# Layer 1 attention with value columns stationary, probabilities normalised before the product, and the mask added by TensorE

**Trace summary.** One profiled execution on the slowest core, in us unless ns is written; L12 is line 12 of the kernel. 1 busy time (PEld: TensorE's weight loads), 2 busy tenths in 40 slices (PEclk: granted clock), 3 DMA queues, 4 the chain that ended last, 5 costly groups with the idle time before them and its releaser, 6 DMA issues. The chain is left out here.

```text
span 2268.1 us, 35263 instructions
## 1 busy us (share of the span) xinstructions
PE 1985.7 (88%) x12082; PEld 1640.5 (72%) x12082; DVE 1604.8 (71%) x4031; ACT 766.1 (34%) x1899; POOL 534.1 (24%) x828
## 2 busy tenths in 40 slices
PE   5849999999989899999968879898989898989897
PEld 4637878887878788787845547777777777777776
DVE  4556858585878768686865557777777777777786
ACT  2304334252434343434422223333333232323332
POOL 0012223131222222222213222222222222222222
PEclk9758879695989888888978979999999999999999
DMA  4000000000000000000030000000000000000000
GB/s 133 0 0 1 1 0 0 0 0 0 0 0 0 0 0 0 0 0 0 0 137 0 0 1 1 1 0 0 0 0 0 0 0 0 0 0 0 0 0 19
DMA packets 13534, 16.97 MB, mean 7 GB/s; under 512 B 5256, under 2 KB 11408, under 8 KB 13088
## 3 DMA queue, kind: packets, MB, share of 16 engines
q1 hardware_dynamic: 12512, 16.01, 2.2%
q10 hardware_dynamic: 960, 0.33, 0.1%
HBM read 15.29 MB, written 1.05 MB: 7 GB/s over the span
## 5 line engine op out<-in xcount | busy, mean ns | idle before, releaser
L1106 POOL TENSOR_TENSOR kk<-kk,edge 128x128 f32<-128x128 f32 x448 | 198.2, 442 | 692.9 <-PE bank L1212 689.8
L1212 PE MATMUL bank<-qp,kk 128*128 128x128 f32 x1792 | 291.7, 288 | 59.2 <-DVE qp L1057 58.9
L1212 PEld LDWEIGHTS bank<-qp,kk 128*128 128x128 f32 x1792 | 239.3, 190 | 124.0 <-DVE qp L1057 107.3
L1711 ACT ACTIVATE sc<-bank,nmax 128x256 f32<-128x256 f32 (+1 forms) x512 | 180.2, 419 | 416.9 <-DVE nmax L1589 416.9
L1051 DVE COPY_PREDICATED pT<-level,bank 128x256 f32<-128x256 uint32 x448 | 233.0, 520 | 94.6 <-PE bank L1212 87.9
L1057 DVE TENSOR_TENSOR qp<-qp,edge 64x128 f32<-64x128 f32 x896 | 274.3, 306 | 6.1
L1139 ACT ACTIVATE hm<-bank,b 128x256 f32<-128x256 f32 x256 | 121.1, 473 | 379.0 <-PE bank L1180 377.8
L1824 PEld LDWEIGHTS bank<-vv,probT 128*128 128x128 f32 x1536 | 213.2, 211 | 44.4 <-ACT probT L1696 35.7
L1824 PE MATMUL bank<-vv,probT 128*128 128x33 f32 x1536 | 215.2, 288 | 23.1 <-ACT probT L1696 22.4
L1396 POOL TENSOR_TENSOR k3T<-k3T,tk 64x512 f32<-64x512 f32 x66 | 84.0, 1273 | 329.7 <-DVE tk L1376 329.7
L1180 PE MATMUL bank<-xnT,w 128*128 128x256 f32 x512 | 153.1, 381 | 0.0
(11 more groups left out here) (341 smaller groups left out, 3707.7 us busy)
## 6 DMA issues: line engine op xcount, KB each, us to landing
w<-in_W SPq DMA_DIRECT2D x2, 2048.0 KB
wqkvg<-in_W_qkvg SPq DMA_DIRECT2D x1, 2048.0 KB
out_x<-x SPq DMA_DIRECT2D x1, 1024.0 KB, 5.1
level<-in_c_level SPq DMA_DIRECT2D x1, 896.0 KB
selk<-in_w_selk SPq DMA_DIRECT2D x1, 768.0 KB, 5.0
wink<-in_w_wink SPq DMA_DIRECT2D x1, 768.0 KB, 6.6
wdq<-in_w_dq SPq DMA_DIRECT2D x1, 576.0 KB, 5.4
up<-in_up2T SPq DMA_DIRECT2D x1, 512.0 KB, 4.0
```

Of the source, the lines that this page charges most:

```text
L1106: pool.tensor_tensor(k, k, two[:, :, 1:2].broadcast_to([P, S // (2 * h), h]), ALU.mult).then_inc(sem("keyed"), 1)
L1212: mm = pe.matmul(ps[:, t * P:(t + 1) * P], kk[:, s, t * P:(t + 1) * P], q, start=True, stop=True)
L1711: ins = act.activation(sc[:, i % 3, h * kn:(h + 1) * kn], ps[:, h * kn:(h + 1) * kn], ACT.Exp, bias=nmax[:, i % 3, h:h + 1])
```

**Old kernel.**

- time, median of 3 (lowest, highest): 2250.56 us (2250.52, 2263.45)
- the profiled execution's own time, and its span: 2270.01 us, 2268.1 us
- busy, whole span: TensorE, VectorE, ScalarE, GpSimd: 88%, 71%, 34%, 24%
- layer 1's mask additions (L1588, VectorE, 192): 100.1 us busy, 521 ns each
- layer 1's row maxima (L1589, VectorE, 192): 132.7 us busy, 691 ns each
- GpSimd addition of 64 x 512 (L1396, qT, 66): 83.3 us busy, 1263 ns each
- turning the probabilities (L1805, TensorE, 832 passes): 143.8 us busy, 297 ns each

**Reference program.**

```python
a1 = _attn(q, k1, v1, causal=True)     # keys from a shared latent
a2 = _attn(q, ks, vs, causal=False)    # 32 selected tokens
a3 = _attn(q, kw, vw, causal=True)     # the tokens themselves
g = gate[:, :, None, None, None]       # softmax((x @ w_gate).mean(axis=1)): three numbers per batch
out = g[:, 0] * a1 + g[:, 1] * a2 + g[:, 2] * a3
out = out.transpose(0, 2, 1, 3).reshape(B, T, N_HEAD * V_HEAD)
return out @ w_proj
# _attn: softmax(mask(q k^T / sqrt(d))) v
```

**Patch.**

- The value product is turned round. Before, 128 x 128 turned probabilities were stationary and 33 columns moved (32 values and a column of ones for the row sum). Now a head's 128 x 32 values are stationary and 128 probability columns move; the result lies by head and column, already turned, with the four heads at four offsets of 32 partitions. All three branches add into one accumulator per group.
- Row sums come from the exponential's accumulator (from a VectorE reduction for the selected tokens). VectorE takes the reciprocal, and GpSimd multiplies the whole tile of probabilities by it. This is a further stage, so values follow scores by four steps instead of three.
- The gates scale the values as ScalarE copies them; the next batch's gates are computed inside the batch before.
- VectorE's scaling of outputs, GpSimd's two additions and TensorE's turning of outputs go.
- VectorE's mask addition goes. A bfloat16 product of the identity and the mask opens each masked bank, and the scores add to it.

```diff
-                                link(dve.tensor_tensor(diag, diag, bc(cst["negmask"][:], hn), ALU.add))
...
+                            diag = ps[:].rearrange("p (h k) -> p h k", h=hn)[:, :, t * P:(t + 1) * P]
+                            pe.matmul(diag, ident_b[:], bc(negmask_b[:], hn), start=True, stop=False, skip_group_check=True)
...
+                def weights(dve, link, u):
+                    n, k, hn = u % RS, UNITS[u][1], heads_of(u)
+                    dve.wait_ge(sem("prob"), u + 1)
+                    if k == 2:
+                        link(dve.tensor_reduce(rsum[:, n, 0:hn], sc[:, n, 0:S].rearrange("p (n k) -> p n k", k=KEEP), X, ALU.add))
...
+                    dve.reciprocal(rr[:, n, 0:hn], rsum[:, n, 0:hn]).then_inc(sem("weights"), 1)
+                def weigh(pool, u):
+                    n, hn, wide = u % RS, heads_of(u), width_of(u)
+                    pool.wait_ge(sem("weights"), u + 1)
+                    p = sc[:, n, 0:wide].rearrange("p (h k) -> p h k", h=hn)
+                    pool.tensor_tensor(p, p, rr[:, n, 0:hn].unsqueeze(2).broadcast_to([P, hn, wide // hn]), ALU.mult).then_inc(sem("weighted"), 1)
...
-                                ins = act.activation(sc[:, i % 3, h * kn:(h + 1) * kn], ps[:, h * kn:(h + 1) * kn], ACT.Exp, bias=nmax[:, i % 3, h:h + 1])
+                                ins = act.activation(sc[:, i % RS, h * kn:(h + 1) * kn], ps[:, h * kn:(h + 1) * kn], ACT.Exp, bias=nmax[:, i % RS, h:h + 1],
+                                                     accum_out=rsum[:, i % RS, h:h + 1])
...
-                            for n in range(4):
-                                hh, j = (n, 0) if t == 0 else (h + n // 2, n % 2)
-                                mm = pe.matmul(outs(t)[:, 2 * k, hh, :], pT[:, u % 2, n * P:(n + 1) * P], vv[:, k, j, g * HG + hh, :], start=j == 0, stop=j == t)
+                        elif t == 0:
+                            for n in range(HG):
+                                mm = pe.matmul(o[n * VH:(n + 1) * VH, 0:P], vv[:, k, 0, g * HG + n, :], pT[:, u % 2, n * P:(n + 1) * P],
+                                               start=u % NG == 0, stop=False, skip_group_check=True)
+                        else:
+                            for j in range(T):
+                                for n in range(2):
+                                    hh, b = h + n, n * T + j
+                                    mm = pe.matmul(o[hh * VH:(hh + 1) * VH, P:S], vv[:, k, j, g * HG + hh, :], pT[:, u % 2, b * P:(b + 1) * P],
+                                                   start=False, stop=last and j == T - 1, skip_group_check=True)
...
-                    def turn_outputs(g, ps):
-                        pe.wait_ge(sem("summed"), (g + 1) * T)
-                        for t in range(T):
-                            mm = pe.transpose(ps[:, t * P:(t + 1) * P], ot[:, g % 2, t, :], ident[:])
```

More of the change, by code:

```diff
@@ L145, in program @@
         ident_b = sb("ident_b", [P, P], BF16)
+        negmask_b = sb("negmask_b", [P, P], BF16)
         ones = sb("ones", [P, P])
@@ L385, in _ @@
                     dve.wait_ge(s_load12, 16 * len(loads12))
+                    dve.tensor_copy(negmask_b[:], cst["negmask"][:])
                     dve.tensor_copy(spread_b[:], spread_f[:]).then_inc(sem("loaded"), 1)
@@ L1290, in lsb @@
                     return lx.enter_context(nc.sbuf_tensor(name, shape, dt))
-                NV = VH + 1
                 cc = lsb("cc", [P, T, P])
@@ L1299, in layer1 @@
                 gate = lsb("gate", [P, 4, 3])
+                gate_now = lsb("gate_now", [P, 3])
                 gsum = lsb("gsum", [P, 1])
@@ L1313, in layer1 @@
                 t2 = lsb("t2", [ROPE, NH, KEEP])
[L1314 to L1318, removed]
+                vv = lsb("vv", [P, 2, T, NH, VH])
+                v2 = lsb("vsel", [P, G1, HG, VH])
+                RS = 4
+                sc = lsb("sc", [P, RS, 512])
+                nmax = lsb("nmax1", [P, RS, T * HG])
+                rsum = lsb("rsum1", [P, RS, T * HG])
+                rr = lsb("rr", [P, RS, T * HG])
                 pT = lsb("probT1", [P, 2, 512])
-                rr = lsb("rr", [P, 3, HG])
-                oo = lsb("oo", [P, T, 3, HG, VH])
-                ot = lsb("ot", [P, 2, T, HG * VH])
                 otT = lsb("otT", [P, G1, S])
@@ L1334, in layer1 @@
                 NU = len(UNITS)
-                LAST = NU + 4
+                LAST = NU + 5
+                BRANCH = (0, 2, 1)
                 PIECES = [("k", 0), ("k", 2), ("q", 0), ("q", 2)]
@@ L1342, in layer1 @@
                 VALUES = [(0, 0), (0, 1), (1, 0), (1, 1)]
-                MERGE_AT = {g * NG + d: (g, t) for g in range(G1) for t, d in ((0, 8), (1, 10))}
-                TURN_AT = {g * NG + 13: g for g in range(G1 - 1)}
+                EVACUATE_AT = {g * NG + NG + 4: g for g in range(G1 - 1)}
                 LARGEST_AT = {19: 0, 20: 1, 22: 2, 24: 3}
                 F_AT = {13: 0, 14: 1}
-                A_NORM, A_TOKENS, A_UNITS, A_SMALL, A_ROOTS, A_LATENTS, A_PLACES, A_SHARED = 13, 17, 18, 19, 20, 23, 27, NU
+                A_NORM, A_TOKENS, A_UNITS, A_SMALL, A_ROOTS, A_LATENTS, A_GATE, A_PLACES, A_SHARED = 13, 17, 18, 19, 20, 23, 25, 28, NU
                 def piece_of(i):
@@ L1354, in piece_of, with out_ps, heads_of, width_of @@
                     return g * NPC + BESIDE.index(k) if g < G1 and k in BESIDE else None
-                def outs(t):
-                    return bank[7 * t][:, 0:3 * HG * NV].rearrange("p (a h v) -> p a h v", a=3, h=HG)
+                def out_ps(g):
+                    return bank[7 * (g % 2)][:, 0:S]
+                def heads_of(u):
+                    g, k, t, h = UNITS[u]
+                    return T * HG if k == 2 else HG if t == 0 else 2
+                def width_of(u):
+                    return S if UNITS[u][1] == 2 else 512
                 def bc(a, n):
@@ L1491, in places_pe, with gate_pe @@
                     mm.then_inc(sem("places_ps"), 1)
[L1493 to L1505, removed]
+                def gate_pe(pe):
+                    for t in range(T):
+                        mm = pe.matmul(SPARE[:, S:S + 3], ones[:], lat[:, t, QL + KVL:NS], start=t == 0, stop=t == T - 1)
+                    mm.then_inc(sem("gate_ps"), 1)
@@ new lines, in gate_shift, with gate_exp @@
+                def gate_shift(dve, link):
+                    dve.wait_ge(sem("gate_ps"), 1)
+                    link(dve.tensor_scalar(gate[:, 0, :], SPARE[:, S:S + 3], 1.0 / S, None, ALU.mult))
+                    link(dve.tensor_reduce(gsum[:], gate[:, 0, :], X, ALU.max, negate=True))
+                    dve.tensor_scalar(gate[:, 1, :], gate[:, 0, :], gsum[:], None, ALU.add).then_inc(sem("gate_in"), 1)
+                def gate_exp(act):
+                    act.wait_ge(sem("gate_in"), 1)
+                    act.activation(gate[:, 2, :], gate[:, 1, :], ACT.Exp).then_inc(sem("gate_exp"), 1)
@@ new lines, in gate_scale @@
+                def gate_scale(dve, link):
+                    dve.wait_ge(sem("gate_exp"), 1)
+                    link(dve.tensor_reduce(gsum[:], gate[:, 2, :], X, ALU.add))
+                    link(dve.reciprocal(gsum[:], gsum[:]))
+                    link(dve.tensor_scalar(gate[:, 3, :], gate[:, 2, :], gsum[:], None, ALU.mult))
+                def weights(dve, link, u):
[3 more added lines that the diff above has]
+                        link(dve.tensor_reduce(rsum[:, n, 0:hn], sc[:, n, 0:S].rearrange("p (n k) -> p n k", k=KEEP), X, ALU.add))
+                    if u >= RS:
+                        dve.wait_ge(sem("weighted"), u - RS + 1)
+                    dve.reciprocal(rr[:, n, 0:hn], rsum[:, n, 0:hn]).then_inc(sem("weights"), 1)
@@ L1516, in _ @@
                         shared_keys(dve, link)
+                        gate_shift(dve, link)
                         for n in range(KEEP // 8):
@@ L1523, in _ @@
                         select(dve, link)
+                        gate_scale(dve, link)
                         link.wait()
@@ L1534, in _ @@
                         link(pool.memset(k1T[ROPE:QL, :], 0.0))
-                        link(pool.memset(vv[:, :, :, :, VH:NV], 1.0))
                         root_mean_squares(pool)
                         link(pool.memset(v2[:], 0.0))
-                        for h in range(HG):
-                            link(pool.memset(v2[h * KEEP:(h + 1) * KEEP, :, h, VH:NV], 1.0))
                         latent_keys(pool, link)
@@ L1550, in _ @@
                         latents_T(act)
+                        gate_exp(act)
                     @block.tensor
@@ L1557, in _ @@
                         latents_pe(pe)
+                        pe.wait_ge(sem("latT"), 1)
+                        gate_pe(pe)
                         for i in range(NPC):
@@ L1563, in _ @@
                             project(pe, 0, i)
+                        pe.wait_ge(sem("gate_in"), 1)
                         places_pe(pe)
@@ L1569, in _ @@
```

(112 more changed lines are left out.)

**After the run.** Faster: a run takes 5.1% less time than it did.

The changed kernel took 2136.89 us (median of 4, 2135.9 to 2143.58) against 2250.54 us before: ratio 0.9492, 95% interval 0.9458 to 0.9527. That is 114 us less, where 32 us less had been forecast with a range of 2165 to 2265 us. The profiled execution took 2143.58 us.

A forecast was written before the change was run, and what follows sets the result against it. TensorE was taken to bound layer 1. Its work rising about 8 us, less 40 us over eight batches from VectorE's late stretch and the batch boundaries, made about 32 us less: 2218 us, range 2165 to 2265 us.

The forecast's parts named there:

- the clock falls where TensorE idles: Layer 1, a batch's end and start: TensorE idles and its clock falls, 25 passes at 0.61 of the clock against 63.
- eight turned value passes take 0.70 us: Layer 1's value product on TensorE: about 0.70 us per unit instead of 0.81 us, 192 units saving some 20 us.
- The mask product's 35 us: Masked banks on TensorE: 192 added bfloat16 products, 250 ns each wide and 150 ns narrow, cost 35 us.
- VectorE's relief: Late in each batch: VectorE loses mask and scaling, gains reciprocals and sums; its shorter late stretch saves perhaps 2 us per batch.
- VectorE as second to TensorE: Layer 1: TensorE bounds, and VectorE is the second engine, close to full only late in a batch.
- The edges: Batch boundaries: gates and output steps leave, a GpSimd multiply of about 1.3 us enters; some 3 us per batch saved net.

**Why the prediction missed the size.**

**The main cause is TensorE's clock, which the prediction left out of its sum.** Seven batches of layer 1 ran 228.6 us at half clock (1.2 instead of 2.4 GHz) before the change and 58.0 us after it, worth up to 85 of the 110 us that they lost; over all executions the clock loss, the span times the share of the clock not granted, fell from 207 to 123 us, up to 84 of the 114 us. The prediction said that the clock falls where TensorE idles, at the edges of a batch, and then added TensorE's work at full clock, so that the clock stood at nothing in its sum. Where the clock falls it had mostly right: of the 16 stretches at half clock that begin in the seven batches of the old kernel, 13 begin just behind waits of TensorE of 0.87 us or more, and three, 14 us together, behind none longer than 0.2 us. What failed is to put nothing for what comes after the fall: the old value passes, with 33 moving columns behind a 128-column weight load, keep the clock low while TensorE has work.

It was shown in the changed kernel itself: with one head's values replaced by those of all four as the stationary tile it took 2177.4 us, and with 33 instead of 128 columns moving in the same passes it took 2223.3 us, for less work and nearly the same idle time (56 against 52 us), with 167.6 instead of 54.6 us at half clock. At each batch's end the clock fell in both, behind waits of 2.0 and 1.6 us; it stayed at half for 6.8 us with 128 columns moving and for 23.9 us or more with 33. With the mask moved alone, a fall of the clock also stands in the trace right behind such passes with no gap before it.

The Trainium skill's page "TensorE: Matmul & The Clock Gate", Part 1, says that the clock has these two levels and that activity, not a boost, releases the throttle; the trace agrees on the levels: its clock records hold 1.0 and 0.5 of full clock and nothing else. The Trainium skill's rule in that page's section "HAM oscillation" speaks of idle gaps alone; by that rule the run with 33 columns, whose waits were the same, would not have slowed, and the measurement decides.

**The step that eight turned value passes take 0.70 us was too high.** They take 0.35 us with four heads side by side and 0.56 us with two: 61 us saved at full clock, where 20 us were forecast. The price had been read from layer 3, which packs two 64-column heads and includes its edges. The Trainium skill's "TensorEngine Tiling (Array Packing)", section "When to Use Tiling", names this very case: swap the operands when the moving dimension is 32, for four tiles. Here four offsets measured 44 ns a pass against 111 ns in one tile: four tiles, but 2.5 times as quick. Yet packing the heads side by side, 77 us of TensorE's work by the same spacing (64 x 0.54 + 128 x 0.33), is worth only 40 us of the time (2177.4 against 2136.9 us): TensorE's idle time in the seven batches is 76 us packed and 52 us in one tile, so waits take part of it back.

**The mask product's 35 us were near in work and wrong in effect.** The mask added by TensorE takes 30 us of it at full clock. But its columns hold the clock: the changed kernel without any mask, neither on TensorE nor on VectorE, took 2163.4 us, 26 us more than with the product. On the old kernel, with VectorE's mask kept, 192 added products left the time where it was (2253.6 against 2250.9 us); there the clock explains only some 4 us of it.

**VectorE's relief was put too low, at 2 us per batch.** With the product turned and the mask added by VectorE the kernel took 2211.4 us, 48 us more than with no mask at all, 6 us per batch. The prediction had taken VectorE as second to TensorE; once TensorE's work is shorter, it waits 58.1 us for probabilities with VectorE's additions, 35.2 us with no mask, and 30.8 us in the changed kernel. Of the clock this relief gave nothing back by itself: with the mask moved alone the clock loss stayed at 208 us, against 207 us before.

**The gains are not a sum.** The mask moved alone gave 12.5 us, the turned product (with the early gates) alone 39 us, and together 114 us. The forecast added its terms one by one. Less the clock, the change is worth at least 30 us (114 less 84), close to the 32 us forecast, but that is luck: the value passes saved 41 us more than their term had, and TensorE idled longer (76 against 55 us in the seven batches).

**The edges were right,** as far as one shows. From the start of the first projection behind the last value pass to the next batch's first scores went 6.5 us before (786.36 to 792.87) and 3.8 us after (599.53 to 603.37), 2.7 us less; 3 us had been forecast. GpSimd's multiply took 1046 ns for 128 x 512, where 1.3 us had been put for it.

What stays open: how the regained clock divides between the value columns and the mask columns, why the mask product added to the old kernel cost no time, and the share of the early gates, which had no run of its own. That the 33 columns keep the clock low was tried in the changed kernel and not in the old one.

**What to carry to other kernels.**

Price TensorE's passes with the granted clock in the sum: where a stage shows half clock while TensorE has work, look for passes whose weight load is longer than their moving columns, and turn them so that the long side moves. Work added to TensorE can then be free, and work taken from it can cost time: here leaving out three quarters of the value columns cost 46 us, and leaving out the mask product 26 us. Price a pair of changes together when they act on the two engines that bound a stage in turn.

**What the runs showed of the hardware.**

- Behind the same waits of 2.0 and 1.6 us the clock stayed at half for 6.8 us where the value passes moved 128 columns, and for 23.9 us or more where they moved 33.
- The clock also fell to half with no recorded gap on TensorE (3.00 of 3.00 us busy ahead of it), among passes most of which moved 32 or 33 columns.
- A float32 pass of 33 columns with a 128-column load takes 101 ns at full clock, one of 128 columns 111 ns: three quarters fewer columns saved a tenth.
- With 32-column stationary tiles, passes into four partition offsets in turn take 44 ns each and into two 70 ns, in groups of eight passes with their edges.
- Reading ScalarE's accumulated row sum is an instruction of its own of 202 ns, 512 times here (103.6 us of ScalarE); what it costs in time was not tried.
